# A two-layer decoder on one core: initial loads split by place of use, and queues reordered at the ends and openings of stages

### Which function is being tuned?

```python
# x: (16, 256, 128), ctx: (16, 64, 96)
x = layernorm(x + L0_attn(x))        # gated linear attention: S = rho*S + (1-rho)*outer(v, k); y = q @ S
x = layernorm(x + L0_xattn(x, ctx))  # cross attention, 8 heads
x = layernorm(x + L0_ffn(x))         # rms norm, top 2 of 8 experts, capacity 128; each expert runs gated
                                     # slot attention (4 heads, 64 slots, chunks of 64); rms norm, projection
x = layernorm(x + L1_attn(x))        # one-head attention, own token masked out
x = layernorm(x + L1_xattn(x, ctx))  # cross attention with layer norms of both inputs
x = layernorm(x + L1_ffn(x))         # attention of 16 heads of 8, plus a mixture of 8 dense experts, top 2
```

### What does the change do?

- **Loads.** The six loads on one semaphore become three groups. The first holds the identity (128 columns of the constants), then x, then the first 512 columns of the weights and the column constants; TensorE, ScalarE and VectorE begin on these. The second is the other constants; VectorE and GpSimd, and TensorE after its first queries, wait for it. The third is the other weights, the context weights and the expert biases; it is awaited at the first cross attention.
- **Start of a round.** TensorE's transposes of round 2 wait for the last head output of round 1 and not for its last variance. ScalarE makes the last two reciprocal deviations of round 1 between its copies of the new round.
- **Expert stage.** The order of a few operations at its opening and in its last half steps and tail differs on three engines; two PSUM banks (tables Z1, Z2) change. Self attention starts with items 0 and 1, and item 3 is normalised within it.
- **Last stage.** The products with head masks (`quad_of`) of items 1 to 3 are placed in other steps; the turned weights and the first bias go into step 0. Items 0 and 1 are normalised in steps 29 and 30, and `finish` of item 2 moves behind the last head division.

The diff, with context cut to a line:

```diff
-        Z1 = [PS[:, n, :] for n in (3, 7, 1, 3)]
-        Z2 = [PS[:, n, :] for n in (2, 6, 2, 5)]
+        Z1 = [PS[:, n, :] for n in (3, 7, 5, 4)]
+        Z2 = [PS[:, n, :] for n in (2, 6, 2, 6)]
         batches = ((0, 1), (1, ITEMS))
...
         def _(sp):
-            for dst, src in ((weights[:], w_pack), (wctx[:], w_ctx), (cols[:], col_pack), (ccols[:], ctx_cols),
-                             (consts[:], const_pack), (bexp[:], b_experts)):
-                sp.dma_start(dst, src).then_inc(S["consts_loaded"].sem, 16)
+            first = W_AT["a_wo"][1]
+            def load_first():
+                sp.dma_start(consts[:, 0:P], const_pack[:, 0:P]).then_inc(S["first_loaded"].sem, 16)
+                load_x(Now(0))
+                sp.dma_start(weights[:, 0:first], w_pack[:, 0:first]).then_inc(S["first_loaded"].sem, 16)
+                sp.dma_start(cols[:], col_pack).then_inc(S["first_loaded"].sem, 16)
+            def load_rest():
+                sp.dma_start(consts[:, P:], const_pack[:, P:]).then_inc(S["consts_loaded"].sem, 16)
+                sp.dma_start(weights[:, first:], w_pack[:, first:]).then_inc(S["rest_loaded"].sem, 16)
+                for dst, src in ((wctx[:], w_ctx), (ccols[:], ctx_cols), (bexp[:], b_experts)):
+                    sp.dma_start(dst, src).then_inc(S["rest_loaded"].sem, 16)
...
-            load_x(Now(0))
+            load_first()
+            load_rest()
             load_context(Now(0))
...
                 if now.round:
-                    pe.wait_ge(*S["var_made"].at(now, 0))
+                    pe.wait_ge(*S["m_attention"].at(now, 0))
                 for it in items:
...
                 keys_queries(0)
+                if now.round == 0:
+                    pe.wait_ge(S["consts_loaded"].sem, 16)
                 for it in range(1, ITEMS):
...
+                if now.round == 0:
+                    pe.wait_ge(S["rest_loaded"].sem, 16 * 4)
                 pe.wait_ge(*S["ctx_loaded"].at(now, ITEMS * 32))
...
                 count(now, 0)
+                gather(now, 0)
                 turn_tokens(now, 1)
-                gather(now, 0)
                 for h in range(UNITS + 3):
                     half_step(now, h)
+                combine(now)
                 sum_squares(now, 2)
-                combine(now)
                 turn_sum(now, 3)
+                sum_squares(now, 3)
                 project(now, 2)
-                sum_squares(now, 3)
                 project(now, 3)
...
                     project(now, 1)
-                    turn_sum(now, 2)
                 if live(h - 2):
...
                     turn_sum(now, 1)
+                if h == UNITS + 2:
+                    turn_sum(now, 2)
                 if h - 3 in (LAST - 4, LAST - 3):
                     scatter(now, (h - 3) % 2)
+                if h == 0:
+                    pe.wait_ge(*S["xT_kept"].at(now, 2 * ITEMS + 2))
                 if live(h):
...
             def self_attention(now):
-                for it in items:
+                def turn_in(it):
                     pe.wait_ge(*S["x_made"].at(now, 2 * ITEMS + it + 1))
                     transpose4(X(it), xs[:, it]).then_inc(*S["xT_made"].up(now))
                 def queries_keys(it):
...
+                turn_in(0)
+                turn_in(1)
                 queries_keys(0)
...
                 values(0)
+                turn_in(2)
+                values(1)
+                turn_in(3)
                 queries_keys(2)
-                values(1)
                 scores(0)
...
                 mm.then_inc(*S["turned"].up(now))
-                pe.wait_ge(*S["m_wT_kept"].at(now, 1))
-                bias(now, 0, 5)
                 for g in range(ALL_SETS):
...
                 scores_and_maxima(now, new, ahead, 0)
+                if g == 0:
+                    pe.wait_ge(*S["m_wT_kept"].at(now, 1))
+                    bias(now, 0, 5)
                 attend(now, g)
...
             act.preload_act_table_set("natural_log_exp_and_others")
-            act.wait_ge(S["consts_loaded"].sem, 16 * 6)
+            act.wait_ge(S["first_loaded"].sem, 16 * 3)
             own = Own(S["act_own"].sem)
...
             def linear_attention(now):
-                keep_xT(now, 0, a_xT)
+                def keep_in(it):
+                    act.wait_ge(*S["xT_made"].at(now, it + 1))
+                    act.activation(a_xT[it], X(it), ACT.Copy).then_inc(*S["xT_kept"].up(now))
+                keep_in(0)
+                keep_in(1)
+                if now.round:
+                    rstd_of(Now(now.round - 1), 5, 2)
+                keep_in(2)
+                keep_in(3)
+                if now.round:
+                    rstd_of(Now(now.round - 1), 5, 3)
                 def keep_keys_queries(it):
...
                 invert(3)
-                for it in range(ITEMS if c else 2):
+                for it in range(3 if c else 2):
                     rstd_of(now, s, it)
...
                 rstd_of(now, 1, 2)
+                gate_exp(now, 0, 0, *batches[0])
                 rstd_of(now, 1, 3)
-                gate_exp(now, 0, 0, *batches[0])
                 made_again(now, 0, 1)
                 scale_tokens(now, 1)
+                keep_first_tokens(now, 0)
                 keep_turned_tokens(now, 1)
                 scale_tokens(now, 2)
-                keep_first_tokens(now, 0)
                 scale_tokens(now, 3)
...
                     half_step(now, h)
-                rstd_of(now, 2, 0)
-                rstd_of(now, 2, 1)
                 output_squares(now, 3)
                 output_rms(now, 3)
+                rstd_of(now, 2, 1)
                 rstd_of(now, 2, 2)
...
                     sigmoid(now, h)
+                if h == UNITS + 2:
+                    rstd_of(now, 2, 0)
                 if h >= UNITS:
...
             def self_attention(now):
-                keep_xT(now, 3, s_xT)
-                act.wait_ge(*S["ms_made"].at(now, 3))
-                power(rstd[:, :, TILES], mv[:, :, TILES, 1], 1.0, EPS).then_inc(*S["rms_made"].up(now))
+                def keep_in(it):
+                    act.wait_ge(*S["xT_made"].at(now, 3 * ITEMS + it + 1))
+                    act.activation(s_xT[it], X(it), ACT.Copy).then_inc(*S["xT_kept"].up(now))
                 def keep_keys(it):
...
+                keep_in(0)
+                keep_in(1)
                 keep_keys(0)
...
                 keep_values(0)
+                keep_in(2)
+                keep_values(1)
+                keep_in(3)
                 keep_keys(2)
-                keep_values(1)
+                act.wait_ge(*S["ms_made"].at(now, 3))
+                power(rstd[:, :, TILES], mv[:, :, TILES, 1], 1.0, EPS).then_inc(*S["rms_made"].up(now))
                 keep_keys(3)
...
                 quad_of(now, 0, 3)
-                quad_of(now, 1, 0)
-                quad_of(now, 1, 1)
-                act.wait_ge(*S["turned"].at(now, ITEMS + 1))
-                for it in items:
-                    e = act.activation(m_cT[it], PS[0:TILES * EXPERTS, 4, it * P:(it + 1) * P], ACT.Copy)
-                e.then_inc(*S["m_wT_kept"].up(now))
                 for g in range(ALL_SETS):
...
                     exp_of(now, g, 1)
+                    if g == 0:
+                        keep_weights(now)
                     if g and n % 2 == 0:
...
                     if g == 0:
-                        quad_of(now, 1, 2)
-                        quad_of(now, 1, 3)
-                    if n % 2 and i + 2 < ITEMS:
-                        quad_of(now, i + 2, n // 2)
+                        quad_of(now, 1, 0)
+                        quad_of(now, 1, 1)
+                    if g in (1, 2):
+                        quad_of(now, 1, g + 1)
+                    if g in (3, 5, 7, 8):
+                        quad_of(now, 2, (3, 5, 7, 8).index(g))
+                    if i == 1 and n % 2:
+                        quad_of(now, 3, n // 2)
+                    if i > 1 and n == 1:
+                        rstd_of(now, 5, i - 2)
                 keep_quad(now, ALL_QUADS - 1)
-                layernorm(now, 5)
+                if now.round + 1 == ROUNDS:
+                    rstd_of(now, 5, 2)
+                    rstd_of(now, 5, 3)
+            def keep_weights(now):
+                act.wait_ge(*S["turned"].at(now, ITEMS + 1))
+                for it in items:
+                    e = act.activation(m_cT[it], PS[0:TILES * EXPERTS, 4, it * P:(it + 1) * P], ACT.Copy)
+                e.then_inc(*S["m_wT_kept"].up(now))
...
                 linear_attention(now)
+                if r == 0:
+                    act.wait_ge(S["rest_loaded"].sem, 16 * 4)
                 cross_attention(now, 1, 0)
...
                 add_up_and_variance(now, 1, 2)
-                add_up_and_variance(now, 1, 3)
                 ranks(now, 0, 0, *batches[0], PS[:, 1, 0:TILES * EXPERTS].rearrange("p (n e) -> p n e", e=EXPERTS), None,
                       g_wide)
+                add_up_and_variance(now, 1, 3)
```

(77 more changed lines are left out.)

### What does the profiler show before the change?

How to read it: one execution, slowest core, us unless ns; L and a number is a source line. 1 busy time by engine, 2 the same in 40 slices (tenths; PEclk the granted TensorE clock), 3 DMA queues, 4 the chain that set the end, 5 groups by cost and what they waited for, 6 DMA issues and landing times.

```text
span 1548.3 us, 31068 instructions
## 1 busy us (share of the span) xinstructions
PE 1334.1 (86%) x12432; PEld 963.0 (62%) x12432; DVE 1219.3 (79%) x2497; ACT 926.9 (60%) x1855; POOL 299.3 (19%) x261
## 2 busy tenths in 40 slices
PE   4687899999988888989967879999999798789886
PEld 2566777777766754544445667777777586444443
DVE  1886999999975867777678779999998758667775
ACT  3565677777754655554473657777777456375443
POOL 0012354232431010000001025341423210100000
PEclk9797999999998989999998879999999998899999
DMA  9910111011100000000010001111101000000001
GB/s 304 283 47 18 42 50 42 29 43 31 29 25 1 11 1 1 2 1 2 1 28 1 1 23 54 39 42 34 43 25 29 18 1 1 1 1 2 1 2 28
DMA packets 79070, 51.71 MB, mean 33 GB/s; under 512 B 5968, under 2 KB 76521, under 8 KB 78672
## 3 DMA queue, kind: packets, MB, share of 16 engines
q1 hardware_dynamic: 74832, 41.62, 9.1%
q0 software_dynamic: 4096, 8.11, 1.9%
HBM read 19.00 MB, written 31.00 MB: 32 GB/s over the span
## 4 chain that ended last, share of the span: by engine, by line
PE 65%; DVE 26%; ACT 5%; issue 3%; SPq 1%; DMA 0%; DVEq 0%; ACTq 0%
PE PS L1196 8%; PE PS L880 7%; DVE arena L2145 5%; DVE xs L2315 5%; PE PS L1238 4%; PE PS L823 3%; PE PS L839 3%; PE PS L867 3%; PE PS L665 2%; PE PS L888 2%; PE PS L505 2%; PE PS L919 2%; DVE xs L1776 2%; PE PS L831 2%; PE PS L896 2%
## 5 line engine op out<-in xcount | busy, mean ns | idle before, releaser
L1697 ACT ACTIVATE arena<-PS 128x512 f32<-128x512 f32 x256 | 138.2, 593 | 144.7 <-PE PS L1196 144.7
L2315 DVE TENSOR_REDUCE xs<-PS 128x4 f32<-128x1024 f32 x128 | 156.0, 1224 | 62.2 <-PE PS L1185 62.2
L1196 PE MATMUL PS<-arena 32*128 32x256 f32 x1024 | 142.7, 398 | 27.4 <-DVE xs L2315 25.5
L1185 PE MATMUL PS<-arena 32*128 32x256 f32 x1024 | 139.7, 408 | 7.5 <-DVE xs L2315 4.6
L1196 PEld LDWEIGHTS PS<-arena 32*128 32x128 f32 x1024 | 91.0, 184 | 87.0 <-issue 82.3
L2483 POOL TENSOR_SCALAR arena<-arena 128x512 f32<-128x512 f32 x56 | 83.2, 1487 | 310.4 <-ACT arena L1517 310.4
L880 PE MATMUL PS<-arena 128*128 128x128 f32 (+1 forms) x1024 | 127.9, 278 | 16.7 <-DVE arena L2145 16.7
L880 PEld LDWEIGHTS PS<-arena 128*128 128x128 f32 x1024 | 119.1, 191 | 28.6 <-DVE arena L2145 28.4
L1521 ACT ACTIVATE arena<-arena 128x512 f32<-128x512 f32 x64 | 40.3, 630 | 108.9 <-POOL arena L2483 89.9
L2145 DVE TENSOR_TENSOR arena<-PS,consts 128x1024 f32<-128x1024 f32 x64 | 78.3, 1224 | 32.8 <-PE PS L867 32.8
L1185 PEld LDWEIGHTS PS<-arena 32*128 32x128 f32 x1024 | 84.6, 188 | 13.2 <-issue 9.3
(11 more groups left out here) (270 smaller groups left out, 3490.3 us busy)
## 6 DMA issues: line engine op xcount, KB each, us to landing
sent<-zero SPq DMA_DIRECT2D x8, 1024.0 KB, 10.3
made<-zero SPq DMA_DIRECT2D x8, 1024.0 KB, 10.2
made<-arena SPq DMA_DIRECT2D x60, 128.0 KB, 1.8
arena<-sent SPq DMA_DIRECT2D x52, 128.0 KB, 2.1
weights<-w_pack SPq DMA_DIRECT2D x1, 3592.0 KB, 11.5
x_in<-x SPq DMA_DIRECT2D x8, 256.0 KB, 5.8
out<-xs SPq DMA_DIRECT2D x8, 256.0 KB, 2.4
consts<-const_pack SPq DMA_DIRECT2D x1, 1125.0 KB, 12.8
```

What stands on the lines that cost most here:

```text
L1185: mm = pe.matmul(max_banks(2 * m + part)[:, h % 2, t * T:(t + 1) * T], lhsT=m_Q[j][lanes, q, at:at + P], rhs=m_K[j][lanes, q, b * T:(b + 1 ...
L1196: mm = pe.matmul(PS[:, h, k * T:(k + 1) * T], lhsT=m_K[j][lanes, q, at:at + P], rhs=m_Q[j][lanes, q, b * T:(b + 1) * T], start=True, stop= ...
L1697: act.activation(m_P[i % 2][:, 4 * (g % 2) + h].rearrange("p k t -> p (k t)"), PS[:, h, :], ACT.Exp, scale=float(SD) ** -0.5).then_inc(*S[ ...
L2315: v.tensor_reduce(mx.rearrange("p t h -> p h t"), max_banks(s).rearrange("p h (t k) -> p h t k", k=T), AX.X, ALU.max, negate=True).then_in ...
```

### How fast was the old version?

| What | Value |
|---|---|
| Median of three runs | 1547.72 us |
| Profiled execution: own time / span of its trace | 1550.07 us / 1548.3 us |
| TensorE matmul busy | 1334.1 us, 86% |
| TensorE weight load busy (overlaps matmul) | 963.0 us, 62% |
| VectorE busy | 1219.3 us, 79% |
| ScalarE busy | 926.9 us, 60% |
| GpSimd busy | 299.3 us, 19% |
| Mean granted TensorE clock | 0.947 of full speed |
| Share of the chain that ended last: TensorE / VectorE / ScalarE | 65% / 26% / 5% |
| Weights, x and constants: sizes of the loads | 3592.0 KB, 4 x 256.0 KB a round, 1125.0 KB |

### What was predicted before the run?

TensorE was said to carry 65% of the chain of waits, but the change to act where it idles. Terms summed to about 31 us, taken as 29 after waits, giving 1518.5 us, range 1509 to 1529.

### Faster or slower?

Change in run time: -1.7%.

The changed kernel takes 1520.76 us (median of four runs, 1518.82 to 1523.19) against 1547.73 us before: 27.0 us less, ratio 0.9831, 95% interval 0.9816 to 0.9846. The forecast was 1518.5 us.

The account below looks back on a forecast made before the run.

Parts of the forecast that it names:

- the order of the first loads: Program start: x and the first weights in place at about 10 us, first transposes no longer at 19.99 us; minus 10 us.
- the linear attention moves forward whole: Behind the first loads: the linear attention, a chain of dependent work, shifts earlier as a whole with the start.
- Experts to self attention: Hand-over to self attention: opening with items 0 and 1 and less VectorE work ahead gives minus 6 us a round, 12 in all.
- Between rounds: Round 2's start: the last head product comes about 2 us earlier and transposes follow it sooner; minus 4 us.
- End of the program: Program tail: two of four normalisations leave it, a short wait for the last heads eats some; minus 1.5 us.
- Opening of the expert stage: Start of the expert stage: the reordered opening gives about 1 us a round, minus 2 us.
- Last stage: Opening of the last stage: masks and bias moved into the steps recover 1 us a round, minus 2 us.
- The feared other side: Last stage: added ScalarE work ahead of the exponentials lengthens each of 64 steps by 0.6 us; 38 us lost, 1557 us.
- some 2 us off for waits: Across stages: some of the gain is given back by waits in the next stage, about 31 us taken as 29.

### Why was the prediction right, and which of its terms were off?

**The main cause.** 11.5 of the 27.0 us gained come from the order of the first loads. With all weights and constants first and then x, 6.0 MB in all, the first transpose began at 20 us; with 64 KB of constants, x, 256 KB of weights and the column constants first, 1.35 MB, it begins at 8.39 us. With the loads alone put back in their old order the changed kernel took 1533.34 us and kept 15.5 of the 27.0 us. The prediction gave this term 10 us, from bytes and the old rate. Its working is loose: it counts 5.8 MB for 6.0 MB, and 1.35 MB at that rate after a start of 2 us give about 6 us and not the 10 us at which it has the data in place; the trace lies between, as the last load of the first group is issued at 3.85 us and lands at 8.35 us. Its claim that the linear attention moves forward whole was right: the first normalisation also came 11.6 us earlier (80.07 to 68.50 us). The Trainium skill, page "DMA: Bandwidth & Descriptors", section "Queues, rings and completion order", says that each DMA engine takes descriptors of a ring in order; the traces agree, as the first group with x in it has landed by 8.35 us, and x landed at 20 us when 5.0 MB lay ahead of it in the queue.

One other part costs as much when it is put back alone: with the head masks, the turned weights and the first bias of the last stage in their old places the kernel took 1535.56 us, 13.3 us lost. But only 8.4 us of that lie in the stretch that this part touches, where the change itself gained 4.6 us, and what else its trace lost lies where its instructions are not. So the start is the largest single place in the traces.

**Experts to self attention: right in direction, half in size.** The step was: items 0 and 1 are normalised early, so the first queries come 6 us earlier a round, 12 in all. With the old order of this hand-over put back alone the kernel took 1527.81 us and lost 6.0 us. Measured from the last matmul of the expert units, the first queries came 4.3 us earlier than in the kernel before and 3.9 us earlier than with the old order put back, not 6. What the step left out is ScalarE's queue. The first queries need ScalarE's copy of the turned tokens, and in the new order this copy still stands behind the reciprocal deviations of items 2 and 3: the turned tokens are there at 464.96 us, the copy starts at 468.10 us, TensorE idles for 3.78 us. VectorE's order and TensorE's order were changed for two items, ScalarE's was not; no run moves these copies, so what that would bring is not shown. Then time is given back inside self attention, where the eight transposes of items 2 and 3 now stand between its matmuls (0.44 us for four of them): first queries to last output take 34.4 us, against 33.3 us in the kernel before and 31.9 us with the old order put back. The last two have the same order and differ in the clock: the first 3 us of queries ran at a granted clock of 0.56 before and at 1.00 in that run. That is part of why this stretch, from the last gates to the first normalisation of sublayer 5, gained 9.3 us from the kernel before to the changed one, but only 6.7 us against the trace with the old order put back.

**Between rounds: right, undersized.** The step gave 4 us for transposes that no longer wait for the last variance, and nothing for the clock. With the end of the last stage put back alone the kernel took 1529.09 us and lost 7.2 us, and the traces give 5.8 us to this place and 1.5 us to the end of the program. The start itself moved by 3.2 us, less than forecast. Another 1.6 us is clock: before, the first projections began 3.4 us after the first transpose, now 1.78 us after it. With the end of the stage put back TensorE was idle for 4.70 us, and the transposes behind it took 3.48 us at a granted clock of 0.57, so mostly at 1.2 GHz; in the changed kernel it is idle for 1.47 us and they run at 1.00, which is 2.4 GHz. An idle stretch on TensorE can be dearer than its length, as here the work behind it ran at half clock. The Trainium skill, page "TensorE: Matmul & The Clock Gate", section "What's actually happening", says that the throttled clock is the default and activity releases it; this place agrees.

**End of the program: right.** Two of four normalisations left the tail, and 1.5 us was forecast; the time behind the last dense-expert matmul went from 13.1 to 11.6 us.

**Opening of the expert stage: wrong in sign.** The step gave minus 1 us a round to the new order. It costs 0.5 us in round 1 and 0.8 us in round 2. Before, VectorE added up item 3 while TensorE made the logits of item 0; now it waits for the logits, ranks, and adds up item 3 afterwards on the path to the next reciprocal deviation. With the old opening the stretch took 13.9 us in every round traced, with the new one 14.4 to 14.7 us. Whether the kernel as a whole gains by the old opening is not shown: 1517.57 us lies below 1520.76 us, but the intervals overlap.

**Last stage: right in direction, undersized.** The step gave 1 us a round to the masks and the bias; the opening became 2.3 us shorter in both rounds (35.6 to 33.3 us). Two parts share in it. ScalarE's last reciprocal deviation of the stage before now comes behind the first two copies; the prediction had no term for that, yet with this one operation in its old place the opening takes 3.2 us more a round in the trace (the kernel as a whole lost 1.8 us, within the intervals). And the masks for items 1 to 3 are in later steps; with them back in front it takes 4.8 and 3.6 us more. The two don't add: each alone leaves the opening slower than neither does (36.5 us and 38.0 or 36.9 us, against 33.3 us for both and 35.6 us for neither, which is the kernel before with all its other parts). With the masks in front the same matmuls ran at half clock (1.86 us for sixteen that took 1.00 us before), so part of what one of them seems to be worth is the clock. Why the clock falls with one and not with neither stays open.

**The feared other side didn't come.** The prediction named what would turn it round: ScalarE's added work could lengthen each step of the last stage by 0.6 us. ScalarE has more to do in the early steps, but the 32 steps take 169.1 us against 168.9 us, and that 0.2 us belongs to the two normalisations put into steps 29 and 30: with the end of the stage put back it is 168.9 us again.

**Why the total came out near.** The terms forecast were 10, 12, 2, 4, 1.5 and 2 us, 31.5 us together, with some 2 us off for waits: 29 us and 1518.5 us (29 us off 1547.7 us is 1518.7 us). The spans of the two traces give 11.6 at the start, 9.3 from the last gates through both hand-overs to sublayer 5, minus 1.3 at the expert openings, 5.8 between rounds, 1.5 at the end and 4.6 in the openings of the last stage. The start, the round's end and the last stage were taken too low, the hand-over and the expert opening too high, and the errors cancel, so that the total came out within 2.3 us is in part luck. 2.1 us net were lost elsewhere: 3.4 us in the expert units and 0.4 us in the steps of the last stage, less 1.7 us gained in the first cross attention. The 3.4 us and the 1.7 us come and go from trace to trace where the order of these stages is the same. Nor do the parts add up when they are put back one at a time: they cost 11.5, 6.0, 7.2, 1.8 and 13.3 us, and the old opening of the expert stage gains 4.3 us, which makes 35.5 us and not 27.0.

### What carries over to other kernels?

When a stage is opened with the first items only, follow the first item through every engine's queue: the gain ends at the one queue where something that belongs to a later item still stands in front. Order initial loads by when they are first used, with their own semaphores; the first matmul now waits for 1.35 MB and had waited for 6.0 MB. An idle VectorE slot in front of a wait is worth filling with work of a later item: moving 2.0 us of such work behind the wait cost 0.5 to 0.9 us.

### What did the runs show of the hardware that was not expected?

The same instruction stream took 295.4, 297.5, 299.3 and 299.3 us for the same 32 units of the expert stage, with the granted clock at 1.00 or at 0.85 in ten microseconds around the fourth unit. The falls of TensorE's clock so put up to 4 us of chance on a stage that itself has few idle stretches, and single traces can't be compared below that. The Trainium skill, page "TensorE: Matmul & The Clock Gate", section "What's actually happening", says of the slow matmuls at a kernel's start that their number is run-variable; in these traces it is the falls in the middle that differ from one execution to the next.

At the start of the program sixteen transposes took 3.68 us (8.39 us on) and at the start of round 2 the same sixteen took 1.78 us, though the windows show a granted clock of 1.00 in both places. The 3.68 us are the length that these transposes have at half clock: with the end of the last stage put back they took 3.48 us at the start of round 2, at a granted clock of 0.57. The window of the changed kernel's start, with the columns of all windows here:

```profile
0.00:20.00 20.00, 11.61 (x32) 6.98 (x33) 0.87 (x2) 8.38 (x14) 0.41 (x5) 1.00 0.92 319
```

A row of 1.00 at the very start of a program doesn't say that the matmuls ran at full speed.
